# Second attention: the output norm's inverse root computed one batch later, together with the next input norm's root

**Trace summary.** The page is one execution under the profiler, slowest core; times in us unless marked ns, Lnnn a source line. Parts: engine busy times, 40 slices in busy tenths (PEclk is TensorE's granted clock), DMA queues, the critical chain, the costliest instruction groups (busy, mean ns, idle before and its releaser), DMA issues. The chain is left out here.

```text
span 950.5 us, 17980 instructions
## 1 busy us (share of the span) xinstructions
PE 706.4 (74%) x4974; PEld 522.8 (55%) x4978; DVE 640.4 (67%) x2330; ACT 497.0 (52%) x1327; POOL 522.4 (55%) x534
## 2 busy tenths in 40 slices
PE   4899999999854725478999999995656655567566
PEld 3466666666543513367888888884534444345323
DVE  3467787777863888645656565654668777875596
ACT  3588778877751239634444444431444444444554
POOL 2265766766673100177777777773876777740002
PEclk9799999999995965589999999997757777889797
DMA  9220222110003730057777778776732333320002
GB/s 260 77 57 1 57 56 57 31 27 2 2 1 113 244 101 22 8 176 237 227 236 239 233 228 239 241 227 190 242 95 76 93 93 95 89 61 1 1 0 89
DMA packets 88034, 107.53 MB, mean 113 GB/s; under 512 B 14433, under 2 KB 77345, under 8 KB 87969
## 3 DMA queue, kind: packets, MB, share of 16 engines
q1 hardware_dynamic: 72608, 58.50, 20.0%
q0 software_dynamic: 15360, 48.25, 17.9%
HBM read 76.84 MB, written 29.88 MB: 112 GB/s over the span
## 5 line engine op out<-in xcount | busy, mean ns | idle before, releaser
L1136 POOL DMA_INDIRECT e_xg<-normed_rows,e_ids x192 | 183.0, 953 | 57.6 <-issue 52.4
L225 POOL TENSOR_TENSOR a_prob<-a_prob,a_rtot 128x1024 f32<-128x1024 f32 x64 | 121.2, 1893 | 95.4 <-DVE a_rtot L563 95.4
L1753 POOL DMA_INDIRECT c_yg<-expert_rows,slot_u x128 | 129.6, 1012 | 37.6 <-issue 37.6
L299 ACT ACTIVATE a_prob<-a_prob,a_ntop 128x256 f32<-128x256 f32 x256 | 126.3, 497 | 5.8 <-DVE a_ntop L559 5.8
L1247 DVE TENSOR_SCALAR e_y<-e_ps_y,e_weight 128x256 f32<-128x256 f32 x192 | 83.5, 479 | 55.7 <-PE e_ps_y L1211 55.7
L1200 PE MATMUL e_ps_h<-e_xgT,e_wsel 128*128 128x128 f32 x768 | 97.6, 281 | 11.0 <-issue 10.3
L1200 PEld LDWEIGHTS e_ps_h<-e_xgT,e_wsel 128*128 128x128 f32 x768 | 90.3, 193 | 27.7 <-issue 27.4
L1167 ACT ACTIVATE e_hT<-e_ps_h 128x256 f32<-128x256 f32 x96 | 36.8, 384 | 125.3 <-PE e_ps_h L1200 123.1
L555 DVE CUSTOM_DVE_ANT_0 a_prob<-a_ps_s,a_mbias 128x256 f32<-128x256 f32 x256 | 92.7, 418 | 7.8 <-PE a_ps_s L424 7.8
L1211 PE MATMUL e_ps_y<-wdown,e_hT 128*128 x384 | 90.9, 380 | 0.0
L1232 DVE COPY e_wsel<-wup 128x256 f32 x192 | 47.7, 310 | 45.3 <-issue 45.3
(11 more groups left out here) (301 smaller groups left out, 1441.5 us busy)
## 6 DMA issues: line engine op xcount, KB each, us to landing
expert_rows<-e_y SPq DMA_DIRECT2D x48, 512.0 KB, 3.7
wup<-in_L_ffn_W_up_dram SPq DMA_DIRECT2D x16, 512.0 KB, 5.2
wdown<-in_L_ffn_W_down_dram SPq DMA_DIRECT2D x4, 2048.0 KB, 9.0
e_xg<-normed_rows,e_ids POOLq DMA_INDIRECT x192
a_ctxb<-in_ctx_dram SPq DMA_DIRECT2D x8, 256.0 KB
normed_rows<-r_xn SPq DMA_DIRECT2D x8, 256.0 KB, 3.2
c_ctxb<-in_ctx_dram SPq DMA_DIRECT2D x2, 1024.0 KB, 7.2
c_yg<-expert_rows,slot_u POOLq DMA_INDIRECT x128, 2.8
```

What stands on the lines that cost most here:

```text
L225: nc.gpsimd.tensor_tensor(prob[:, i % 4], prob[:, i % 4], r, ALU.mult).then_inc(normed, 1)
L299: ins = nc.scalar.activation(prob[:, i % 4, j], prob[:, i % 4, j], ACT.Exp, bias=ntop[:, i, j:j + 1], scale=SCALE, accum_out=tot[:, i, j:j ...
L1136: nc.gpsimd.indirect_dma_start(xg[:, k, j, :], None, XN, bass.IndirectOffsetOnAxis(ap=ids[:, half, k * U + j:k * U + j + 1], axis=0)).then ...
L1753: nc.gpsimd.indirect_dma_start(yg[:, k, t, j, :], None, Y, bass.IndirectOffsetOnAxis(ap=slot_u[:, b * TB + t, j:j + 1], axis=0)).then_inc( ...
```

**Timings so far.**

| | us |
|---|---|
| median of 3 runs | 959.87 (958.37 to 961.07) |
| the profiled execution | 952.53, span 950.5 |
| TensorE matmul busy | 706.4 (74%) |
| VectorE busy | 640.4 (67%) |
| GpSimd busy | 522.4 (55%) |
| ScalarE busy | 497.0 (52%) |
| gathers of the second attention, GpSimd | 129.6 in 128 instructions |
| second attention's batches, first input root to last output root | 688.8 to 880.7 |

**Task.**

```python
x = x + _L0_ffn_ref(_layernorm(x), ...)              # top 8 of 64 experts, summed per row
x = x + _L1_xattn_ref(_layernorm(x), ctx_1024, ...)  # the second attention
x = x + _L1_ffn_ref(_layernorm(x), ...)              # the last layer

def _layernorm(x, axis=-1, eps=1e-05):
    m = jnp.mean(x, axis=axis, keepdims=True)
    v = jnp.var(x, axis=axis, keepdims=True)
    return (x - m) / jnp.sqrt(v + eps)

def _rmsnorm(x, scale):
    var = jnp.mean(jnp.square(x), axis=-1, keepdims=True)
    return x * jax.lax.rsqrt(var + 1e-06) * (1 + scale)

# second attention: 4 heads of 64, one shared key and value head
xn, mn = _rmsnorm(x, rms_scale), _rmsnorm(mem_seq, rms_scale)
q = rope(xn @ q_w) * 64 ** -0.5
k, v = rope(mn @ k_w), mn @ v_w
probs = softmax(where(mem_mask, q @ k.T, -2.38e38))
out = (probs @ v) @ out_w

# last layer: activations are scaled by the largest |x| of all rows
scale = sigmoid(clip_factor) * max(abs(x)) / 127
```

**Modification.** The output norm's root of batch b-1 no longer has a place of its own between the gathers. VectorE writes the two variances of the input norm and the two of the output norm side by side into one tile, and one GpSimd power operation turns up to four columns into roots, at the place where the input root stood: it takes the input variance of batch b and the output variance of batch b-2. VectorE writes XF one batch later (batch b-2 in the turn of batch b), so the means and roots are held in two copies. The last turn writes XF for two batches, and the last two output roots are still computed alone.

```diff
-        va = sb("c_va", [P, TB])
-        rsx = sb("c_rsx", [P, TB])
+        var = sb("c_var", [P, 2 * TB])
+        rs = sb("c_rs", [P, 2, 2 * TB])
...
-        mv3 = sb("c_mv3", [P, TB, 2])
-        v3 = sb("c_v3", [P, TB])
-        rs3 = sb("c_rs3", [P, TB])
+        mv3 = sb("c_mv3", [P, 2, TB, 2])
...
-            def root_x(b):
+            def roots(b):
+
                 wait_alone(pool, m["va_done"], b + 1, m["pool_apart"])
-                nc.gpsimd.tensor_tensor(rsx[:], va[:], half[:, 0:TB], ALU.pow).then_inc(m["rsx_done"], 1)
+                n = TB
+                if b >= 2:
+                    wait_alone(pool, m["v3_done"], b - 1, m["pool_apart"])
+                    n = 2 * TB
+                nc.gpsimd.tensor_tensor(rs[:, b % 2, 0:n], var[:, 0:n], half[:, 0:n], ALU.pow).then_inc(m["rs_done"], 1)
 
             def root_out(b):
                 wait_alone(pool, m["v3_done"], b + 1, m["pool_apart"])
-                nc.gpsimd.tensor_tensor(rs3[:], v3[:], half[:, 0:TB], ALU.pow).then_inc(m["rs3_done"], 1)
+                nc.gpsimd.tensor_tensor(rs[:, b % 2, TB:2 * TB], var[:, TB:2 * TB], half[:, 0:TB], ALU.pow).then_inc(m["rs_done"], 1)
...
             for b in range(1, B):
                 gather(b, 0, 5)
-                root_x(b - 1)
-                gather(b, 5, 12)
-                if b >= 2:
-                    root_out(b - 2)
-                gather(b, 12, 16)
-            root_x(B - 1)
+                roots(b - 1)
+                gather(b, 5, TB * TOP)
+            roots(B - 1)
             root_out(B - 2)
             root_out(B - 1)
...
             def norm_out(b):
-                dve.wait_ge(m["rs3_done"], b + 1)
-                for t in range(TB):
-                    nc.vector.tensor_scalar(XF[:, b * TB + t, :], row(b, t), mv3[:, t, 0:1],
-                                            rs3[:, t:t + 1], ALU.subtract, ALU.mult).then_inc(m["xf_done"], 1)
+                dve.wait_ge(m["rs_done"], b + 3)
+                for t in range(TB):
+                    nc.vector.tensor_scalar(XF[:, b * TB + t, :], row(b, t), mv3[:, b % 2, t, 0:1],
+                                            rs[:, b % 2, TB + t:TB + t + 1], ALU.subtract, ALU.mult).then_inc(m["xf_done"], 1)
...
                 mask_max(b, 1)
-                if b:
-                    norm_out(b - 1)
+                if b >= 2:
+                    norm_out(b - 2)
+                if b == B - 1:
+                    norm_out(B - 2)
                 combine(b + 1, 4)
                 recip(b, 0)
```

More of the change, by code:

```diff
@@ L1714, in second_attention @@
             cst_done cmv_done csq_done rsc_in rsc_done cT_ready cT_done kv_ready kv_done ka_done kr_done kT_ready kT_done
-            mom_stat moments va_done rsx_done xn_done xT_ready xT_done q_ready qa_done qr_done qT_ready qT_done
+            mom_stat moments va_done rs_done xn_done xT_ready xT_done q_ready qa_done qr_done qT_ready qT_done
             scores masked ntop_done exped rtot_done normed pv_done enc_done
-            added proj_ready x_done st3 mv3_done v3_done rs3_done xf_done amax_done dve_apart pool_apart act_apart""".split()
+            added proj_ready x_done st3 mv3_done v3_done xf_done amax_done dve_apart pool_apart act_apart""".split()
         m = {n: sem("c_" + n) for n in names}
@@ L2066, in moments @@
                 wait_alone(dve, m["moments"], TB * (b + 1), m["dve_apart"])
-                nc.vector.tensor_scalar(va[:], mv[:, :, 1], 1.0 + 1e-6, 1e-11, ALU.mult, ALU.add).then_inc(m["va_done"], 1)
+                nc.vector.tensor_scalar(var[:, 0:TB], mv[:, :, 1], 1.0 + 1e-6, 1e-11, ALU.mult, ALU.add).then_inc(m["va_done"], 1)
             def norm(b):
-                dve.wait_ge(m["rsx_done"], b + 1)
+                dve.wait_ge(m["rs_done"], b + 1)
                 for t in range(TB):
-                    nc.vector.tensor_scalar(xn[:, t, :], row(b, t), mv[:, t, 0:1], rsx[:, t:t + 1], ALU.subtract, ALU.mult).then_inc(m["xn_done"], 1)
+                    nc.vector.tensor_scalar(xn[:, t, :], row(b, t), mv[:, t, 0:1], rs[:, b % 2, t:t + 1], ALU.subtract, ALU.mult).then_inc(m["xn_done"], 1)
             def rope_q(b):
@@ L2114, in finish @@
                 for t in range(TB):
-                    nc.vector.bn_aggr(mv3[:, t, :], stats3[:, t, :]).then_inc(m["mv3_done"], 1)
+                    nc.vector.bn_aggr(mv3[:, b % 2, t, :], stats3[:, t, :]).then_inc(m["mv3_done"], 1)
                 wait_alone(dve, m["mv3_done"], TB * (b + 1), m["dve_apart"])
-                nc.vector.tensor_scalar(v3[:], mv3[:, :, 1], 1e-5, None, ALU.add).then_inc(m["v3_done"], 1)
+                nc.vector.tensor_scalar(var[:, TB:2 * TB], mv3[:, b % 2, :, 1], 1e-5, None, ALU.add).then_inc(m["v3_done"], 1)
             def norm_out(b):
-                dve.wait_ge(m["rs3_done"], b + 1)
+                dve.wait_ge(m["rs_done"], b + 3)
                 for t in range(TB):
-                    nc.vector.tensor_scalar(XF[:, b * TB + t, :], row(b, t), mv3[:, t, 0:1],
-                                            rs3[:, t:t + 1], ALU.subtract, ALU.mult).then_inc(m["xf_done"], 1)
+                    nc.vector.tensor_scalar(XF[:, b * TB + t, :], row(b, t), mv3[:, b % 2, t, 0:1],
+                                            rs[:, b % 2, TB + t:TB + t + 1], ALU.subtract, ALU.mult).then_inc(m["xf_done"], 1)
                 wait_alone(dve, m["xf_done"], TB * (b + 1), m["dve_apart"])
```

**After the run.** Run time went down by 0.54%.

The changed kernel took 953.13 us (median of 13 runs, 950.26 to 957.91) against 958.98 us for the kernel before (13 runs, 955.07 to 961.07): a ratio of 0.9946, 95% interval 0.9928 to 0.9963, or 5.2 us less (3.5 to 6.9). On another chip it took 955.18 us against 958.79: again 0.9946 (0.9923 to 0.9970). The ratios are worked out from all runs and need not be those of the medians, which are 0.9939 and 0.9962. 953.8 us was predicted, in a range of 950.8 to 957.3.

The account below looks back on a forecast made before the run. GpSimd was taken to pace the second attention's middle batches, VectorE the last batch. Gains 3.7 + 5.0 less 1.6, 0.3 and 0.7 made 6.1 us: 953.8 us predicted, between 950.8 and 957.3.

Parts of the forecast that it names:

- a help to GpSimd in one batch: Batch before the steady ones: VectorE's output norm also leaves it, 1.47 us by the last batch's rows, so VectorE can follow.
- The freed root: Second attention: output root leaves the middle of GpSimd's gathers, gaining 3.7 us in one batch and about 5.0 over four.
- the wider root: GpSimd's root of four columns should take 1.05 us, 0.32 more on each of five batches: 1.6 us lost.
- each of the next four batches would gain 1.24 us: Steady batches: the stop costs 0.31 us waiting, 1.02 work and a 0.2 gap where a gather would have had 0.30.
- The loop of VectorE: Second attention: VectorE's loop with the wider root at 21.1 us, GpSimd's at 21.9, so GpSimd stays the bound by a little.
- The gathers were priced at their old duration: Middle batches of the second attention: GpSimd issues sixteen gathers a batch back to back, one each 1.25 us.
- The last batch: Bound by VectorE: pays 0.3 us for its root; two output norms ahead of the first reciprocal lose 0.7 us.
- The last layer should only shift: All gain falls before the last layer, which waits for the second attention and should only move earlier.
- lose to a lower clock: Last layer: TensorE's clock a tenth less over some 75 us costs 8 us, time near 962 us; slower given chance 0.05.

**Why the prediction was right in its number, and where its steps failed.**

The kernel before took 958.8 us and the changed one 953 to 955 us, a gain of 5.2 us with an interval of 3.5 to 6.9; 6.1 us was predicted. The total is right, but only part of it came the way that was forecast, so that the two agree is in good part luck.

**The main cause.** The change has two parts: VectorE writes its output norm one batch later, and GpSimd computes the output root together with the next input root, no longer between its gathers. With VectorE's part alone, and GpSimd's roots where they had been, the kernel took 954.72 us against 958.79, a ratio of 0.9958 (0.9937 to 0.9979): 4.0 of the 5.2 us. On the same chip the whole change took 955.18 us, so the times don't show that GpSimd's part adds anything. With the new tiles but the old order it took 960.45 against 958.46, a ratio of 1.0019 (0.9989 to 1.0049), so the memory layout isn't it. The place of VectorE's output norm is therefore the main cause in the times. The prediction gave that move a value only as a help to GpSimd in one batch, and a cost of 0.7 us in the last.

**How that part acts is shown only in part.** It doesn't shorten the batches: with it alone the time from the first normalised row to the point where ScalarE starts to normalise the last batch was 178.1 us, against a mean of 178.0 in four profiles of the old order (176.8 to 179.4). The difference lies behind that point: 83.2 us to the end, against 83.6, 85.7, 85.9 and 86.1. Over nine profiles (those of two kernels with added work on TensorE left aside, one of which doesn't fit) this stretch follows the moment at which TensorE's granted clock returns to 2.4 GHz, from 83.2 us when it is back 5.1 us behind that point to 86.1 us when it takes 9.8 us. All five profiles with VectorE's norm a batch late had it back within 7.9 us, three of the four of the old order only after 9.2 us or more. Why the order of work would shift that moment isn't settled, since one and the same kernel showed 5.6 and 9.8 us. About 2 of the 4 us are thereby placed, on one profile of that kernel; for the rest no stretch was found.

**The freed root: right for GpSimd in one batch, mis-sized in four.** It was said that without its stop GpSimd would gain 3.7 us less 0.3 for the wider root in the batch where it used to wait for the variance, and that VectorE could follow. Four profiles of the old order have 24.8 to 26.1 us from the root of batch 1 to that of batch 2, the changed kernel 22.13 and 22.02: 3.4 us on average. For GpSimd this step holds. It was also said that each of the next four batches would gain 1.24 us less 0.32. They took 91.90 and 92.16 us together, against 91.2 to 91.3: a loss of 0.6 to 0.9 us where a gain of 3.7 was forecast. This is the step that failed, for two reasons, which make up the shortfall between them: to the 87.6 us of the forecast came 1.9 us of waiting and 2.5 us of slower gathers.

- The loop of VectorE was put at 21.1 us, for VectorE alone and without a word on the clock. The real loop runs through ScalarE and TensorE as well. Between the points where ScalarE begins to normalise the probabilities of a batch, the changed kernel needs 21.8 us when the granted clock was 0.61 to 0.63 while TensorE turned them, and 22.9 us when it was 0.50, all of it at 1.2 GHz. So GpSimd, freed in one batch, stood 1.86 us for VectorE's variance in the next, which took 24.05 us. With added transposes, behind which the low clock lay on this work in every batch, the kernel before needed 23.67 us a batch instead of 22.79 and 964.6 us in all against 958.5.
- The gathers were priced at their old duration. With the root gone from their middle, more of them began while VectorE was adding rows gathered before, and such a gather lasts until about 0.82 us after the addition ends: 14 of 64 took over 1.2 us instead of 0.95, against 4 of 64, and their sum rose by 2.5 us.

**What of it reached the loop: 2.0 us.** From ScalarE's normalisation of the second batch to that of the seventh, five batches, all four profiles of the old order have 114.0 us, the changed kernel 112.0 and 112.2. For the same five batches 3.4 + 3.7 = 7.1 us was forecast. Even the 3.4 us of the first were GpSimd's alone: the normalisations of the first two batches stood 22.1 us apart on average before and 21.9 after. With VectorE's part alone the five took 114.4 us, so in the traces these 2.0 us come with GpSimd's part, though the times on that chip don't show them.

**The last batch: right.** 0.3 us for the wider root and 0.7 us for the reciprocal were forecast. ScalarE waited 0.65 us for the reciprocal; with the second output norm behind the reciprocals the wait was gone and the stretch 0.8 us shorter. Up to there GpSimd's part and this loss together gave 2.3 us (175.7 us against 178.0 from the first normalised row to the last batch's normalisation).

**The last layer should only shift: not quite.** From the end of the last maximum to the end of the span it took 67.5 us in both profiles of the changed kernel, against 67.5, 68.2, 68.4 and 68.5 in the old order: 0.6 us less on average. The stretch between the last batch's normalisation and that maximum, still in the second attention, varied more, from 15.9 to 17.5 us over the nine profiles, with the same work. The forecast feared that the layer would lose to a lower clock and come out at 962 us; the layer took no longer.

The traces thus account for 2.3 us up to the last batch's normalisation, 0.7 us behind it (84.6 against a mean of 85.3) and 0.3 us outside the span: 3.3 of the measured 5.2 us. What is missing isn't located. Both profiled executions of the changed kernel took longer than its medians (957.9 and 957.5 us against 953.1 and 955.2). Their second attention began at 695 and 696 us, where the old order has 690 to 695 and three other kernels with the late norm 691 to 693; this scatter hides more than 2 us.

**What to carry to other kernels.**

- An engine that is freed of a stop gains only up to the next loop behind it. That loop has to be added up through all its engines, here at both clocks that TensorE shows in it (21.8 and 22.9 us a batch), and a gain is counted where the loop is read, not at the freed engine.
- When the paced engine's stop goes, look at what its next operations will lie beside, and which of the two begins first: here gathers began during VectorE's additions and gave back 2.5 us.
- When the profiled execution isn't near the timed median, take two or three profiles of the same kernel and compare stretches; and run each half of a change alone, since the half that carries the argument need not be the half that carries the time.

**What the runs showed of the hardware that was not expected.**

- A gather issued by GpSimd that begins while VectorE adds two float32 tiles in SBUF lasts until the addition has ended and 0.81 to 0.83 us more: so did all 117 in the steady batches of eleven profiles that began with 0.20 to 0.65 us of such an addition left, the longest 1.47 us instead of 0.95. A gather that was under way when the addition began was not held: of 179 such, all but one took 0.94 to 1.02 us, and the nine that began together with an addition took 0.95 to 0.96. The Trainium skill, "SBUF — State Buffer", section "Who interferes with whom", says that such an addition contends with GpSimd's reads, and infers that the making of descriptors for a DMA isn't held up by it; here the instructions that issue gathers did get slower beside it, and the measurement decides. Which step inside them waits isn't shown.
- TensorE's low stretch can be moved by work that nobody reads. Forty transposes of 4.6 us in all, put into a gap of 7.8 us, left the clock to fall later, onto the work that was waited for, and with them the kernel before took 6 us more (964.6 against 958.5).
- The same kernel's last stretch, from the last batch's normalisation on, took 83.6 us in one execution and 86.1 in another, with TensorE's clock as the one thing seen to differ.
- The time outside the span was 2.05 us for all kernels with two semaphores for the roots and 1.72 us for all with one. These 0.33 us belong to the gain and stand in no trace.
